# Gate and up weights kept in memory order, their planes picked in the weight load, and the survey of the weights moved into the attention phase

**Profile.** How to read it: one execution, slowest core, us unless ns; L and a number is a source line. 1 busy time by engine, 2 the same in 40 slices (tenths; PEclk the granted TensorE clock), 3 DMA queues, 4 the chain that set the end, 5 groups by cost and what they waited for, 6 DMA issues and landing times. The chain is left out here.

```text
span 2924.5 us, 58891 instructions
## 1 busy us (share of the span) xinstructions
PE 2788.7 (95%) x24336; PEld 1292.1 (44%) x24336; DVE 2086.9 (71%) x2166; ACT 1723.2 (59%) x2212; POOL 382.8 (13%) x267
## 2 busy tenths in 40 slices
PE   6999969999999999999999988899999999999997
PEld 3877823333333333333333323344444444444443
DVE  3788758988888888888898876764545455555553
ACT  3766668888889888988889874422222222222221
POOL 2888820000000000000000000000000000000000
PEclk8999979999999999999999998999999999999999
DMA  4465455557554584557655452210101010101000
GB/s 156 138 181 165 109 126 136 133 128 159 136 123 106 126 172 121 119 122 154 145 122 126 106 127 100 77 44 1 44 1 44 0 44 0 44 1 43 1 15 15
DMA packets 199945, 271.34 MB, mean 93 GB/s; under 512 B 94352, under 2 KB 143504, under 8 KB 185872
## 3 DMA queue, kind: packets, MB, share of 16 engines
q0 software_dynamic: 18432, 123.74, 18.8%
q1 hardware_dynamic: 181264, 143.99, 17.9%
HBM read 111.97 MB, written 42.20 MB: 53 GB/s over the span
## 5 line engine op out<-in xcount | busy, mean ns | idle before, releaser
L1035 ACT ACTIVATE squares<-pair_ps 128x1024 f32<-128x1024 f32 (+3 forms) x1152 | 1049.6, 961 | 126.1 <-PE pair_ps L912 118.3
L1206 DVE TENSOR_TENSOR powers<-squares 128x2048 f32<-128x2048 f32 x404 | 906.8, 2285 | 125.9 <-ACT squares L1035 124.1
L932 PE MATMUL pair_ps<-powers,shared 128*32 128x512 f32 (+3 forms) x4608 | 558.9, 560 | 16.1 <-ACT squares L1035 14.8
L950 PE MATMUL pair_ps<-powers,ones 128*32 128x512 f32 (+3 forms) x3744 | 445.1, 550 | 0.0
L1536 ACT ACTIVATE shared<-ring,unscale 128x512 f32<-128x512 f32 x128 | 87.9, 687 | 525.8 <-PE ring L1443 525.8
L912 PE MATMUL pair_ps<-q_stack,shared 128*32 128x512 f16 (+3 forms) x5120 | 362.0, 367 | 16.9 <-ACT squares L1035 14.1
L1457 PE MATMUL y_ps<-w_down,kept 128*128 128x512 f16 x1536 | 339.8, 381 | 10.6 <-DVE kept L1653 10.6
L1613 DVE SCALAR_TENSOR_TENSOR hid<-ring,unscale,shared 128x512 f32<-128x512 f32 x128 | 95.9, 749 | 299.1 <-ACT shared L1536 299.1
L912 PEld LDWEIGHTS pair_ps<-q_stack,shared 128*32 128x32 f16 x5120 | 138.7, 97 | 354.0 <-issue 272.4
L912 PE MATMUL pair_ps<-first_q,shared 128*32 128x512 f16 (+3 forms) x4096 | 283.0, 361 | 9.4 <-DVE ones L1101 7.6
L1457 PEld LDWEIGHTS y_ps<-w_down,kept 128*128 128x128 f16 x1536 | 151.0, 98 | 195.2 <-DVE kept L1653 11.1
(11 more groups left out here) (176 smaller groups left out, 3356.8 us busy)
## 6 DMA issues: line engine op xcount, KB each, us to landing
power_sum<-powers POOLq DMA_DIRECT2D x108, 1024.0 KB, 7.9
shared<-qk_scr SPq DMA_DIRECT2D x128, 128.0 KB, 5.0
x_in<-in_x SPq DMA_DIRECT2D x32, 256.0 KB, 3.0
v_scr<-v_out SPq DMA_DIRECT2D x32, 256.0 KB, 3.6
qk_scr<-qk_round SPq DMA_DIRECT2D x32, 256.0 KB, 2.5
qk_scr<-qk_rest SPq DMA_DIRECT2D x32, 256.0 KB, 2.4
first_q<-qk_scr SPq DMA_DIRECT2D x64, 128.0 KB, 3.2
shared<-v_scr SPq DMA_DIRECT2D x32, 256.0 KB, 6.6
```

The source lines that it names most:

```text
L932: mm = pe.matmul(sums_ps(j)[hh * D:(hh + 1) * D, 0, n0:], v_grp[:, i, hh * D:(hh + 1) * D], both(powers, st, POWBUF)[:, hh, n0:], start=(i ...
L950: mm = pe.matmul(sums_ps(j)[hh * D:(hh + 1) * D, 1, n0:], ones[:, :], both(powers, st, POWBUF)[:, hh, n0:], start=(i == 0), stop=(st == ch ...
L1035: act.activation(half(squares, u, SQBUF)[:, :, n0:], score_ps(u)[:, :, n0:], ACT.Square).then_inc(squares_ready, 1)
L1206: dve.tensor_tensor(pw[:, :, :], sq[:, :, :], sq[:, :, :], ALU.mult).then_inc(dve_powers, 1)
```

**Starting point.**

| what | value |
| --- | --- |
| median of 3 timed runs | 2928.69 us (2923.19 to 2933.91) |
| profiled execution, its own time | 2926.34 us |
| its span in the trace | 2924.5 us |
| TensorE busy, share of the span | 2788.7 us, 95% |
| VectorE busy | 2086.9 us, 71% |
| ScalarE busy | 1723.2 us, 59% |
| VectorE in the stretch 800 to 1200 us (attention) | 350.3 of 400 us |
| TensorE in the same stretch | 390.6 of 400 us |
| waits of TensorE on the hidden values in the stretch 1740 to 1965 us: gate and up | 11.0 us in 3 |
| the same, projection of the next chunk | 4.8 us in 1 |

**Computes.**

```python
h = layernorm(x) * (1 + ca) + sa                      # modulation from silu(c) @ wmod
q, k, v = split(h @ w_qkv); q, k = layernorm(rope(q)), layernorm(rope(k))
a = tril((q @ k.T) ** 4)                              # polynomial attention, causal
x = x + ga * ((a / a.sum(-1)) @ v) @ w_out
h = layernorm(x) * (1 + cb) + sb
u = silu(h @ w_gate) * (h @ w_up)
u = keep the two largest of each four neighbouring columns of u by size, zero the others
x = x + gb * (u @ w_down)
```

**Modification.** Gate and up are converted in the order of memory, and the plane is picked in the weight load, by an address step of four float16 values. The survey leaves the projection; it runs in the first three attention groups, one weight each, as four loads of 1 MB and 16 reductions of 512 columns on VectorE, one every second step. The scales follow in the last group. The gating of w_out and the conversions in the last group are spread over every second step, and some loads there are placed later. The projection's loop takes more of its steps into the loop body and peels fewer.

```diff
 def first_slices(keep):
-            .rearrange("p (r k a n) -> p r k a n", r=2, k=KT, a=PLANES) for n in range(2)]
+            .rearrange("p (r k n a) -> p r k n a", r=2, k=KT, a=PLANES) for n in range(2)]
...
-        FIRST, PEELED, TAIL, LAST = -2, 8, NB - 10, NB + 2
+        FIRST, PEELED, TAIL, LAST = -2, 6, NB - 4, NB + 2
...
-                if surveys(s):
-                    t = s - SURVEY
-                    wait(sp, surveyed, t - 1)
-                    for n in range(3):
-                        sp.dma_start(weight_piece[par][:, n, :], weight_rows[n][:, bass.ts(t, E)]).then_inc(piece_loaded[par], 16)
...
-                if surveys(s):
-                    t = s - SURVEY
-                    wait(dve, piece_loaded[par], (t - par) * (3 * 8) + 3 * 16)
-                    dve.tensor_reduce(piece_max[:, bass.ts(t, 3)], weight_piece[par][:, :, :], axis=AX.X, op=ALU.max,
-                                      apply_absolute_value=True).then_inc(surveyed, 1)
...
-        NORMAL_AT = [chunk_end[j] + WEIGH_LAG + 7 for j in range(NCH)]
+        NORMAL_AT = [chunk_end[j] + WEIGH_LAG + 10 for j in range(NCH)]
+        SURVEY_AT = (52, 72, 92, 112)
...
-        HIGH_AT = [LAST_START + 9, LAST_START + 17]
+        HIGH_AT = [LAST_START + 10, LAST_START + 19]
         REST_AT = [LAST_START + 13, LAST_START + 21]
-        GATE_AT, SCALES_AT = 12, 60
+        GATE_AT, SCALES_AT = 40, 60
...
+            def load_weights(g, q):
+                wait(sp, surveyed, (g * len(SURVEY_AT) + q) * KT)
+                sp.sem_inc(load_open, 1)
+                sp.dma_start(weights[:, :, :], quarters[g][q]).then_inc(weights_loaded, 16)
...
-            starts += [(REST_AT[0] + 1.6, load_half, 2), (REST_AT[0] + 3.6, load_half, 3)]
-            starts += [(LAST_START + BPC * 3 + 3 + WEIGH_LAG + 1.5, load_rows, 0), (REST_AT[1] + 3.6, load_first_att, 0)]
+            starts += [(REST_AT[0] + 2.6, load_half, 2), (REST_AT[0] + 6.6, load_half, 3)]
+            starts += [(LAST_START + BPC * 3 + 3 + WEIGH_LAG + 1.5, load_rows, 0), (REST_AT[1] + 6.6, load_first_att, 0)]
...
+            def survey(g, q, p):
+
+                dve.wait_ge(weights_loaded, (g * len(SURVEY_AT) + (q + 1)) * 16)
+                dve.tensor_reduce(piece_max[:, g, bass.ts(q * KT + p, 1)], weights[:, p, :], axis=AX.X, op=ALU.max,
+                                  apply_absolute_value=True).then_inc(surveyed, 1)
...
-                        if g == NG - 1 and 0 <= st - REST_AT[w] < KT:
-                            slice_rest(w, st - REST_AT[w])
+                        if g == NG - 1 and (st - REST_AT[w]) % 2 == 0 and 0 <= st - REST_AT[w] < 2 * KT:
+                            slice_rest(w, (st - REST_AT[w]) // 2)
...
-        w_gate = sb("w_gate", [P, PARTS, KT, IC - 1, PL, P], F16)
-        w_up = sb("w_up", [P, PARTS, KT, IC - 1, PL, P], F16)
+        w_gate = sb("w_gate", [P, PARTS, KT, IC - 1, P, PL], F16)
+        w_up = sb("w_up", [P, PARTS, KT, IC - 1, P, PL], F16)
...
-                            mm = pe.matmul(bank[:, :], part_of(w, wp, k, i)[:, a, :], hT[par][:, hp, k, :],
+                            mm = pe.matmul(bank[:, :], part_of(w, wp, k, i)[:, :, a], hT[par][:, hp, k, :],
...
-                    op = act.activation(part_of(w, 0, h * HALF + k, i), staged[n % 2][:, k, :].rearrange("p (c a) -> p a c", a=PL),
+                    op = act.activation(part_of(w, 0, h * HALF + k, i), staged[n % 2][:, k, :].rearrange("p (c a) -> p c a", a=PL),
...
-                    op = dve.scalar_tensor_tensor(out=part_of(w, 1, row, i), in0=staged[n % 2][:, k, :].rearrange("p (c a) -> p a c", a=PL),
+                    op = dve.scalar_tensor_tensor(out=part_of(w, 1, row, i), in0=staged[n % 2][:, k, :].rearrange("p (c a) -> p c a", a=PL),
```

More of the change, by code:

```diff
@@ L248, in projection_phase @@
         v_out = [sb(f"v_out{i}", [P, E]) for i in range(2)]
-        weight_piece = [sb(f"weight_piece{i}", [P, 3, E]) for i in range(2)]
-        piece_max = sb("piece_max", [P, 16 * 3])
         xT_ps = pb("xT_ps", [P, KT, P])
@@ L288, in projection_phase @@
         rest_stored = [sem(f"rest_stored{i}") for i in range(2)]
-        piece_loaded = [sem(f"piece_loaded{i}") for i in range(2)]
-        surveyed = sem("surveyed")
         w_out_loaded = sem("w_out_loaded")
@@ L298, in projection_phase @@
         qk_dst = qk_scr.rearrange("a (c p) n -> a p c n", p=P)
-        weight_rows = [ins[w].rearrange("(p k) n -> p (k n)", p=P) for w in ("w_gate", "w_up", "w_down")]
-        FIRST, PEELED, TAIL, LAST = -2, 8, NB - 10, NB + 2
[L306 to L311, removed]
+        FIRST, PEELED, TAIL, LAST = -2, 6, NB - 4, NB + 2
         def live(t):
@@ L479, in step @@
                     dve.tensor_scalar(x_shift[:, :], x_mv[:, 0:1], x_rstd[:, :], -1.0, ALU.mult, ALU.mult).then_inc(xshift_done, 1)
-                if surveys(s):
-                    t = s - SURVEY
-                    wait(dve, piece_loaded[par], (t - par) * (3 * 8) + 3 * 16)
-                    dve.tensor_reduce(piece_max[:, bass.ts(t, 3)], weight_piece[par][:, :, :], axis=AX.X, op=ALU.max,
-                                      apply_absolute_value=True).then_inc(surveyed, 1)
-            steps(dve, step)
[L487 to L491, removed]
+            steps(dve, step)
         @block.scalar
@@ L627, in attention_phase @@
         kept_scale = sb("kept_scale", [P, 1])
+        weights = keep["feed"][:, :].rearrange("p (k e) -> p k e", k=KT)
+        piece_max = sb("piece_max", [P, 3, NCH // 2 * KT])
+        own_max = keep["own_max"]
         raw_half = [keep["feed"][:, n * 2 * CHUNK:(n + 1) * 2 * CHUNK].rearrange("p (k n) -> p k n", k=HALF_ROWS) for n in range(2)]
@@ L679, in attention_phase @@
         first_att_loaded = sem("first_att_loaded")
+        weights_loaded = sem("weights_loaded")
+        surveyed = sem("surveyed")
+        own_ready = sem("own_ready")
         steps = [(j, i) for j in range(NCH) for i in range(BPC * (j + 1))]
@@ L779, in attention_phase @@
         PACKED_AT = [chunk_end[j] + WEIGH_LAG + 3 for j in range(NCH)]
-        NORMAL_AT = [chunk_end[j] + WEIGH_LAG + 7 for j in range(NCH)]
+        NORMAL_AT = [chunk_end[j] + WEIGH_LAG + 10 for j in range(NCH)]
+        SURVEY_AT = (52, 72, 92, 112)
+        SURVEYS = 3 * len(SURVEY_AT) * KT
+        OWN = 6
+        quarters = [ins[w].rearrange("(q p k) n -> q p (k n)", p=P, q=4).rearrange("q p (k e) -> q p k e", k=KT)
+                    for w in ("w_gate", "w_up", "w_down")]
         w_out = keep["w_out"][:, :].rearrange("p (k e) -> p k e", k=KT)
@@ L836, in store @@
                 sp.dma_start(att_dst[g, :, j * CHUNK:(j + 1) * CHUNK], att[j % 2][:, :]).then_inc(att_stored[j % 2], 16)
+            def load_weights(g, q):
+                wait(sp, surveyed, (g * len(SURVEY_AT) + q) * KT)
+                sp.sem_inc(load_open, 1)
+                sp.dma_start(weights[:, :, :], quarters[g][q]).then_inc(weights_loaded, 16)
             def load_half(g, n):
                 w, h = n // 2, n % 2
+                sp.wait_ge(surveyed, SURVEYS)
                 wait(sp, first_rest, n - 1)
@@ L857, in _ @@
             starts = [(REST_AT[0] - 40, load_half, 0), (REST_AT[0] - 39.5, load_half, 1)]
-            starts += [(REST_AT[0] + 1.6, load_half, 2), (REST_AT[0] + 3.6, load_half, 3)]
-            starts += [(LAST_START + BPC * 3 + 3 + WEIGH_LAG + 1.5, load_rows, 0), (REST_AT[1] + 3.6, load_first_att, 0)]
+            starts += [(REST_AT[0] + 2.6, load_half, 2), (REST_AT[0] + 6.6, load_half, 3)]
+            starts += [(LAST_START + BPC * 3 + 3 + WEIGH_LAG + 1.5, load_rows, 0), (REST_AT[1] + 6.6, load_first_att, 0)]
+            surveys = [(at - 9.5, load_weights, q, 0) for q, at in enumerate(SURVEY_AT)]
             after = [event for event in ends if event[0] >= LAST_START]
@@ L874, in group @@
                 own = inside + (first if is_first(g) else later)
+                if g < 3:
+                    own += surveys
                 if g == NG - 1:
@@ L1045, in group @@
                     for w in range(2):
-                        if g == NG - 1 and u % HALVES == 1 and 0 <= st - HIGH_AT[w] < KT:
-                            slice_high(w, st - HIGH_AT[w])
+                        if g == NG - 1 and u % HALVES == 1 and (st - HIGH_AT[w]) % 2 == 0 and 0 <= st - HIGH_AT[w] < 2 * KT:
+                            slice_high(w, (st - HIGH_AT[w]) // 2)
             def slice_high(w, k):
@@ L1054, in slice_high @@
                 act.wait_ge(kv_free, spaces_free(2 * w))
-                act.activation(slices[w][:, 0, k, :, :], raw_half[h][:, k % HALF_ROWS, :].rearrange("p (c a) -> p a c", a=PLANES),
+                act.activation(slices[w][:, 0, k, :, :], raw_half[h][:, k % HALF_ROWS, :].rearrange("p (c a) -> p c a", a=PLANES),
                                ACT.Identity, bias=0.0, scale=scale[:, w:w + 1]).then_inc(first_high, 1)
@@ L1075, in _ @@
                                pattern=[[1, P]], channel_multiplier=-1).then_inc(triangle_ready, 1)
```

(30 more changed lines are left out.)

**After the run.** Change in run time: -1.1%.

The changed kernel takes 2893.71 us as the median of 5 runs (2888.79 to 2898.27), the kernel before 2928.69 us. The ratio is 0.9885, with a 95% interval from 0.9866 to 0.9904: faster by 1.2%, or some 34 us. The profiled execution took 2892.03 us.

A forecast was written before the change was run, and what follows sets the result against it. The prediction took TensorE to bound both stages that the change enters. Its terms summed to 12 + 8 + 5 - 4 = 21 us saved, so about 2,907 us, between 2,885 and 2,940.

The forecast's parts named there:

- The term for the first chunk of the last stage: In the last stage's first chunk, in-order gate and up conversions cut TensorE's waits: 10 us back, 12 with the clock.
- The term for the last attention group: In the last attention group, later, sparser conversions remove TensorE's 6.30 us loss and slow matmuls after it: 8 us gained.
- The term for the projection: In the projection, the survey's 28.0 us leave VectorE, where several engines are near full: about 5 us gained.
- The cost in attention: In attention, 48 added reductions put 28 us on VectorE; buffers take most, 4 us come through as a cost.
- The open price: Last stage, strided weight loads: hidden under 216 ns up to twice 98 ns; at 392 ns, about 540 us added.

**Why the prediction was right, and where it was not.**

The forecast was 2,907 us, within 2,885 to 2,940; measured were 2,893.7 us. The direction and the range held; the gain was 35 us in the medians instead of 21. In the trace, the three stretches where the forecast saw gains gave 19.8 us against its 25, and the one where it saw a cost of 4 gave another 14.5.

**The main cause** is the memory order of gate and up. With that part alone the kernel took 2903.98 us against 2923.5 us, 19.5 us less, and the changed kernel as a whole is 35 us faster. The conversions no longer gather planes by reads at an address step of 16 bytes (the forecast had them write across planes too, but the writes were in order before): 708 ns instead of 1,210 on ScalarE, 749 instead of 1,130 on VectorE. Alone, this gave 9.6 us in the first chunk of the last stage and 10.2 us in the last attention chunk (the last 512 queries of the fourth group of heads), where eight such conversions stand on a ScalarE that was busy 292 of 335 us in that group before. The Trainium skill, page "SBUF — State Buffer", section "Specifications (TRN2)", says that full bandwidth needs at least two accesses to each 16-byte line. The gathering read made one to each line, and the traces agree with that rule in direction (1,210 against 708 ns).

**The term for the first chunk of the last stage**, 12 us (10 of waits and 2 of clock), was nearly right: 10.5 in the changed kernel, 9.6 by the memory order alone. Of TensorE's four waits there that the forecast counted, 15.8 us in all, two of 6.2 and 2.2 us were left.

**The term for the last attention group**, 8 us, came out at 4.3, and its reason was wrong. The forecast said that later and sparser conversions would remove TensorE's 6.30 us wait for ScalarE's squares. It was the shorter conversions that did, on the old timetable: that chunk fell from 100.08 to 89.90 us with the memory order alone, and ScalarE's wait for loads of weight halves, where TensorE's wait came from, from 6.9 to 3.3 us. Part of that is the load itself, which landed 4.3 instead of 8.2 us after its issue, for a reason that no run shows. The new timetable makes the attention rows of the first chunk of the last stage arrive late: their load is issued 4.6 us later in the chunk than on the old timetable and lands 8.4 instead of 5.4 us after its issue. TensorE waits 5.52 us for them and then runs 32 matmuls in 15.72 instead of 14.00 us. After that wait the granted clock averaged 0.77 from 1719 to 1727 us, so that part of these matmuls ran at 1.2 instead of 2.4 GHz; from 1727 us on it was 1.00. With the old timetable put back into the changed kernel the chunk took 90.49 instead of 95.81 us.

**The term for the projection**, 5 us for moving the survey out of it, was right in size: 5.0 in the trace, and 5.8 us for the survey's move alone (1.5 to 9 by its interval). What the survey had held up there, by VectorE's time or by its loads, is not shown.

**The cost in attention**, 4 us for the added reductions, was wrong in sign: attention up to its last chunk became 14.5 us shorter, 7.3 of it in the third chunk and 6.3 in two others. The forecast read the diff's added reductions and passed over two other edits: the normalisation of a chunk 10 instead of 7 steps after the chunk's sums, and the gating of w_out at step 40 of the first group instead of step 12, spread over every second step. In the kernel before, VectorE stood idle 23.2 us at the normalisation, waiting in order for inverse denominators that come by DMA through memory, and the four gatings stood beside one of these waits in the third chunk. With the normalisation moved alone the kernel went from 2923.5 to 2912.16 us, 11.3 us (7 to 15 by its interval): a gain that the sum left out. But in the changed kernel, where the gating is moved too, the normalisation put back cost 3.8 us, within the runs' spread. The third chunk took 33.6 us before, 27.9 with either edit in place, and 26.3 with both; the gating was not run alone. The 6.3 us lie in two chunks whose waits on sums added up by DMA came and went between kernels, and stay unassigned. The reductions themselves cost TensorE nothing that can be seen: with only the survey moved, attention up to its last chunk took 1261.73 us against 1266.34, and VectorE's idle time before the fourth powers went from 125.9 to 100.2 us.

**The open price**, the weight load at a stride of four float16 values, was judged rightly as likely hidden. It takes 114 instead of 98 ns, and the seven later chunks of the last stage take the same 997.39 us in both traces. A step of 8 bytes makes two accesses to a 16-byte line. By the same section of the Trainium skill (page "SBUF — State Buffer", "Specifications (TRN2)") that is still full bandwidth. The measured load is 16% longer, so the rule holds only nearly here.

Taken one by one, the three parts (memory order, normalisation, survey) give 19.5 + 11.3 + 5.8 = 36.6 us, close to the 35 us measured together. They are not independent, though: the moved gating does part of what the normalisation does, and the new timetable takes some 5 us back in the last attention chunk. That the sum comes so near is within the runs' spread and no proof of the shares.

**What to carry to other kernels.**

Put an awkward address step where it hides: a stationary operand that loads in half the time of its matmul can bear it, a conversion on an engine that the chain waits for can't. Read every constant in a diff: on an engine that works in order, an instruction that waits for a trip through memory belongs as many steps later as the trip takes, since everything behind it waits too; what that wait costs depends on what else stands beside it. When one part of a change removes a stall, check whether another part that was meant for the same stall still earns its place.

**What the runs showed of the hardware.**

A read of float32 with a step of 16 bytes made a conversion of 128x512 to float16 1.7 times as long on ScalarE (1,210 against 708 ns) and 1.5 times on VectorE (1,130 against 749 ns). A weight load of 128x128 float16 with a step of 8 bytes took 114 instead of 98 ns, and matmuls that start 216 ns apart hid all of it. Idle time of an engine off the critical path did not say what it cost: with 20 to 24 us of the same waits on VectorE, the third chunk of attention took 4 to 7 us longer than the 26.3 us it takes without them where four extra passes of VectorE stood beside the wait, and 1.5 us longer where they stood elsewhere.
